# Moving loads across the stage boundaries of a four-stage kernel, and an eviction to a later place on ScalarE

## The chip, the cores and the metric

One core of a Trainium2 chip runs the whole program. The metric is the device time of one launch in microseconds, the median of several runs. The profiled execution is a run of its own with its own time.

## What is computed

Input x is 16 images of 64 x 64 pixels with 96 channels, float32. There are two layers.

```
# layer 0
x = x + conv(group_norm(x))     # per image: upsample by 2 (FFT), 96 -> 384 channels,
                                # quadratic polynomial, 384 -> 96, low-pass, every second pixel
# layer 1, tokens t = x as (16, 4096, 96)
h = relu(bn(layer_norm(t) @ w1.T))               # 96 -> 192 channels
X = fft(h, axis=tokens)
xr = relu(X.real*diag(r) - X.imag*diag(i) + rb)
xi = relu(X.imag*diag(r) + X.real*diag(i) + ib)
t = t + bn(ifft(xr + 1j*xi).real @ w2.T)
t = t + ffn(layer_norm(t))                       # 96 -> 384 -> 96, values rounded to 8 bits before each product
```

The Fourier transform of 4096 tokens is done as two short transforms, one along the 64 rows and one along the 64 columns of an image, as matrix products.

## The kernel before

The program is four blocks, one after the other. Each has one instruction list per engine (TensorE, ScalarE, VectorE, GpSimd, and SyncE, called SP, which issues every DMA). A block ends in a barrier of all engines. Inside a block everything is ordered by semaphores; the order of each engine's list is written out by hand. Images are handled in eight pairs.

**Image layer** (`conv_layer`). It leaves its result t1 in DRAM. The last part of each image goes a long way: VectorE copies a strip u (`keep_down`, L736), SP sends it to a DRAM buffer zt (`send`), loads it back transposed as z (in the tile `wide`), TensorE multiplies it with `down_h` (24 matmuls, `rows_down`, L1060 for the last image), VectorE adds that to the residual `res`, and SP stores `res` to t1. For the last image, z's last piece, these matmuls, additions (`residual`, L1180) and stores (`store_last`, L915) are done in the next block.

**Row stage** (`attention_rows`). It works through 64 units of 8 token columns each, 16 units for each of four values of q. Per unit: statistics on VectorE (`stats`, L1140), their root on GpSimd, normalise on VectorE (L1155), transpose on TensorE (L1013), copy on ScalarE, projection (L1025), relu, row transform (L1042), and two copies into a store buffer `seg`, the first by ScalarE (L1107), the second by VectorE (L1162). SP stores it with four DMAs (`store`, L931). There are four such buffers, so the copy of unit g + 4 waits for the store of unit g. SP's list before is: the last send of u, one load of tokens (768 KB), seven constants of this stage (`PRE`, L937; the last two are gamma and beta, each 97 x 192, read from one row and repeated over 97 partitions), the last z, seven more token loads, 32 constants of the two later stages (`next_constants`, L944: `fwd` and `back` of 2,112 KB each, and 30 small ones), `store_last`, and then the stores with a load for the next q after every even unit. VectorE's list begins with statistics of unit 0, a wait for all of `PRE`, the fold of gamma and beta into w1 (L1189 to L1194), statistics of unit 1, four of the six residual additions, the normalise of unit 0, the other two additions, statistics of unit 2.

**Column stage** (`attention_columns`). It goes over 33 frequency bins in five groups of 7 or 6 bins per pair of images; 40 groups in all, each of three chunks of channels (u = 0, 1, 2). Per chunk: TensorE makes the spectrum in PSUM (`frequencies`, L1389), ScalarE runs three activations of it (`spectrum`: a2 L1467, b L1469, e L1471) and later a fourth (`negative`), VectorE combines them (L1552 and following). Per group: two narrow products on TensorE (`narrow`, L1404, L1410) whose results ScalarE evicts (`keep_narrow`, L1490), then four inverse transforms (`columns`, L1427). VectorE copies the first two of them (`keep_columns`, L1599), between its own operations in chunk 0, ScalarE the other two (L1501) in chunk 1. The function `between(k)` in ScalarE's list says where these evictions stand: `between(0)` is called between a2 and b, `between(1)` between b and e. The narrow evictions stand at `between(0)` in chunks 0 and 2. TensorE's second narrow product waits for the first eviction, and its third and fourth inverse transform wait for VectorE's first and second copy.

**Last layer** (`finish`). It works through 64 units again. SP loads column results `cols` (four DMAs) and the token rows t (one DMA of 768 KB, L1745) for each of eight parts: u = 0 or 1, four parts each. TensorE adds both in PSUM (`back`, L1832: row transform plus identity times t), ScalarE copies it out (L1912), VectorE makes statistics (L1982). Before the steady loop VectorE does the statistics of seven tiles and normalises three. t of u = 0 is loaded into the tile `wide`, which the column stage uses for its results until its end.

Of the kernel before, what the change touches and what calls it, by code (L numbers as in the profile page):

```python
# [5 lines left out]
F32 = mybir.dt.float32  # L6
# [7 lines left out]
IMAGES, SIDE, C = 16, 64, 96  # L14
PAIRS = IMAGES // 2
# [15 lines left out]
RB = 4  # L31
# [90 lines left out]
def conv_layer(nc, x, w, k, t1, zt, inv1, inv2, kept):  # L122
# [32 lines left out]
    with ctx:  # L155
# [100 lines left out]
        def _(sp):  # L256
# [86 lines left out]
            all_images(sp, image)  # L343

# [448 lines left out]
def attention_rows(nc, x, w, k, t1, zt, inv1, kept, sent, rows_out, next_constants, next_loaded):  # L793
# [19 lines left out]
    with ctx:  # L813
# [36 lines left out]
        t_loaded = [[sem(f"t_loaded{u}_{part}") for part in range(PARTS)] for u in range(U)]  # L850
        stats_ready = sem("stats_ready")
# [21 lines left out]
        def _(sp):  # L873
# [17 lines left out]
            def send_last():  # L891

                x = ND - 1
                for rp in range(2):
                    at = RB * C * (2 * (x % 2) + rp)
                    sp.dma_start(zt[x // 2, :, at:at + RB * C], u_tile[SIDE * rp:SIDE * (rp + 1), x % US, :])\
                        .then_inc(sent["u_sent"], 16)

# [35 lines left out]
            send_last()  # L934
            load(0, 0, 0)
            for tile, source in PRE:
                sp.dma_start(tile, source).then_inc(loaded, 16)  # L937
            load_last_z()
# [4 lines left out]
            for tile, source in next_constants:  # L943
                sp.dma_start(tile, source, allow_slow_non_contiguous=True).then_inc(next_loaded, 16)  # L944
            for piece in range(RPIECES):
                store_last(piece)
            for q in range(PAIRS // U - 1):
                for g in range(UNITS):
                    store(q, g)
                    if g % 2 == 0:  # L950
                        load_next(q, g // 2 // PARTS, g // 2 % PARTS)
            for g in range(UNITS):
                store(PAIRS // U - 1, g)
# [172 lines left out]
        def _(dve):  # L1126
            dve.sem_inc(odd_kept, 1)

            def stats(q, n, b):

                u, part, j = place(n)
                if b == 0 and j == 0:
                    dve.wait_ge(t_loaded[u][part], 16 * (q + n // UNITS) + 16)
                if b == 0:
                    dve.wait_ge(rooted, UNITS * q + n + 1)

                    dve.sem_inc(begun, 1)
                for w_ in range(TR_W):
                    at = C * (2 * TR_W * (2 * part + j) + TR_W * b + w_)
                    last = nc.vector.bn_stats(st[:, n % 2, TR_W * b + w_, :, :], t[:, u, at:at + C])  # L1140
                last.then_inc(stats_ready, 1)
# [88 lines left out]
def attention_columns(nc, held, fwd, back, held_loaded, held_count, kept, inv2, rows_in, cols_out):  # L1230
# [37 lines left out]
    with ctx:  # L1268
# [41 lines left out]
        def _(sp):  # L1310
# [40 lines left out]
            for G in range(2, GROUPS_ + 2):  # L1351
                if G < NB:
                    load_next(PAIRS // U - 1, G)
                store(PAIRS // U - 1, G - 2)
# [94 lines left out]
        def _(act):  # L1449
# [9 lines left out]
            def spectrum(it, c, between):  # L1459

                n, u = KB[c // CHUNKS % NB], c % CHUNKS
                count = STEPS * it + c
                act.wait_ge(x_full, count + 1)

                act.wait_ge(taken, count + 1)
                real, imag = halves(c)
                nc.scalar.activation(a2[:, c % 2, 0:n, :], real, ACT.Identity, bias=rb2[:, u:u + 1], scale=r2[:, u:u + 1])  # L1467
                between(0)
                nc.scalar.activation(b[:, c % 2, 0:n, :], imag, ACT.Abs, scale=i_[:, u:u + 1]).then_inc(b_ready, 1)  # L1469
                between(1)  # L1470
                nc.scalar.activation(e[:, c % 2, 0:n, :], real, ACT.Identity, bias=ib[:, u:u + 1], scale=i_[:, u:u + 1])\  # L1471
                    .then_inc(e_ready, 1)

# [31 lines left out]
            def step(it, c, more, first):  # L1505
# [3 lines left out]
                def between(k):  # L1509

                    if u == 0 and k == 0 and 0 <= G - 2 and (more or G - 2 < GROUPS_):
                        keep_narrow(it, G - 2, 1)
                    if u == 1 and 0 <= G - 2 and (more or G - 2 < GROUPS_):
                        keep_columns(it, G - 2, k + 2)
                    if u == 2 and k == 0 and 0 <= G - 1 and (more or G - 1 < GROUPS_):
                        keep_narrow(it, G - 1, 0)

                if c < STEPS or more:
                    spectrum(it, c, between)
                else:  # L1520
                    between(0)
                    between(1)
                if c and (c - 1 < STEPS or more):
                    negative(it, c - 1)
# [110 lines left out]
def finish(nc, held, held_loaded, held_count, kept, t1, cols_in, out):  # L1635
# [16 lines left out]
    with ctx:  # L1652
# [13 lines left out]
        t = [kept["wide"], sb("t", [128, ROW])]  # L1666
# [25 lines left out]
        t_loaded = [[sem(f"t_loaded{u}_{part}") for part in range(PARTS)] for u in range(U)]  # L1692
# [39 lines left out]
        def _(sp):  # L1732
            def load(q, u, part):
# [10 lines left out]
                row = slice(C * at.start, C * at.stop)  # L1744
                sp.dma_start(t[u][:, row], t1[bass.ds(U * q + u, 1), :, row].rearrange("o p n -> (o p) n"))\  # L1745
# [347 lines left out]
def program(nc, x, w, k, out):  # L2093
# [4 lines left out]
    with ExitStack() as ctx:  # L2098
# [5 lines left out]
        last, last_pre = finish_constants(ctx, nc, w, k)  # L2104
        with ExitStack() as matrices:
# [6 lines left out]
            attention_columns(nc, middle, fwd, back, held_loaded, len(constants_), kept, inv2, rows, cols)  # L2112
        finish(nc, last, held_loaded, len(constants_), kept, t1, cols, out)
# [33 lines left out]
```

## Time and profile before

| | us |
|---|---|
| median of 3 runs (3239.25 to 3242.05) | 3241.73 |
| profiled execution, its own time | 3241.68 |
| its span, first to last instruction | 3238.9 |
| TensorE / VectorE / ScalarE busy | 93% / 65% / 61% of the span |
| image layer ends, row stage's SP begins | 1896.8 |
| row stage's last store issued, column stage's SP begins | 2284.1, 2287.0 |
| column stage's last store issued, last layer's SP begins | 2780.5, 2783.0 |

Times in a trace count from the span's start. In rows of engines and of SP the columns are start, length, engine, line, operation, tile written <- tile read, how many in the row, and in brackets the idle time before it with what ended it. A busy TensorE is not TensorE at its peak. "Issue" as a releaser means that the profile shows nothing that the engine waited for.

### The profile page before, as it was taken

What the parts mean: (1) busy time and instruction counts of PE and PEld (TensorE: products, weight loads), DVE (VectorE), ACT (ScalarE), POOL (GpSimd) and SP (SyncE); (2) the same over time, 40 slices, a digit from 0 to 9 for tenths busy, and PEclk for the clock granted to TensorE, in tenths of its full rate; (3) what the DMA queues carried; (4) which work ended last, traced back from release to release, by engine and by line L of the source; (5) the groups of instructions that cost most, each with busy time, mean ns of one, the idle gap of its engine ahead of it and who ended that gap; (6) DMA issues with size and microseconds to landing.
All of it is one profiled execution on the core that took longest, in us unless ns stands there. A gap on an engine that the chain in (4) does not pass through costs nothing. (4 is left out here: it accounts for less than half of the span.)

```text
span 3238.9 us, 102671 instructions
## 1 busy us (share of the span) xinstructions
PE 3019.5 (93%) x41592; PEld 2429.0 (75%) x41592; DVE 2102.3 (65%) x5527; ACT 1965.3 (61%) x3105; POOL 1217.6 (38%) x1693
## 2 busy tenths in 40 slices
PE   5999999999999999999999979999799999688886
PEld 5888888888888888888888856666688888444443
DVE  3645655645546556556555556777577778599997
ACT  3555555555555555555555535666577777499997
POOL 4533424424424334334333335666000000166665
PEclk9999999999999999999999989999899999899997
DMA  2425534534444454355245378775966664888772
GB/s 89 71 50 107 87 63 97 87 73 89 78 83 96 68 87 104 55 95 108 46 78 88 63 187 244 222 218 164 197 162 156 164 160 119 173 190 187 182 167 69
DMA packets 369532, 390.32 MB, mean 121 GB/s; under 512 B 193606, under 2 KB 333994, under 8 KB 368810
## 3 DMA queue, kind: packets, MB, share of 16 engines
q1 hardware_dynamic: 369066, 383.77, 53.7%
q8 instruction: 334, 5.47, 0.8%
q14 instruction: 132, 1.08, 0.1%
HBM read 220.09 MB, written 163.58 MB: 118 GB/s over the span
## 5 line engine op out<-in xcount | busy, mean ns | idle before, releaser
L716 DVE TENSOR_TENSOR c_s<-c_lin,c_ph 128x384 f32<-128x384 f32 x1152 | 638.4, 554 | 722.0 <-ACT c_lin L617 715.8
L617 ACT ACTIVATE c_lin<-c_ph,c_coef 128x384 f32<-128x384 f32 x1152 | 720.0, 670 | 461.0 <-PE c_ph L478 448.7
L492 PE MATMUL c_pv<-c_w,c_s 128*64 128x96 f32 x13824 | 656.0, 249 | 0.0
L492 PEld LDWEIGHTS c_pv<-c_w,c_s 128*64 128x64 f32 x13824 | 583.9, 137 | 95.9 <-issue 95.9
L389 POOL CAST c_x_hi<-c_xn 96x384 fp32r<-96x384 f32 x384 | 193.1, 503 | 1086.6 <-ACT c_xn L609 1084.6
L609 ACT ACTIVATE c_xn<-c_px,c_shift,c_rstd 96x384 f32<-96x384 f32 x384 | 254.3, 662 | 389.0 <-PE c_px L461 387.2
L473 PE MATMUL c_ph<-c_x_hi,c_w_hi 97*128 97x384 f32 x1152 | 429.7, 373 | 2.0 <-POOL c_x_hi L389 1.5
L391 POOL TENSOR_TENSOR c_x_lo<-c_xn,c_x_hi 96x384 fp32r<-96x384 f32 x384 | 385.3, 1003 | 30.8
L478 PE MATMUL c_ph<-c_x_lo,c_w_hi 97*128 97x384 f32 x1152 | 391.0, 339 | 0.1
L474 PE MATMUL c_ph<-c_x_hi,c_w_lo 97*128 97x384 f32 x1152 | 388.5, 337 | 0.0
L473 PEld LDWEIGHTS c_ph<-c_x_hi,c_w_hi 97*128 97x128 f32 x1152 | 216.4, 188 | 68.2 <-issue 25.7
L505 PE MATMUL c_pe<-c_v,c_down_w 128*64 128x192 f32 x2304 | 219.9, 326 | 1.1 <-DVE u L736 1.1
L1389 PE MATMUL m_px<-fwd,m_a 128*128 128x128 f32 x1584 | 202.3, 279 | 18.8 <-DMA m_a<-rows 15.0
L1801 POOL TENSOR_TENSOR f_tn<-f_tn,f_z 128x768 f32<-128x768 f32 x64 | 162.1, 2534 | 151.2 <-DVE f_z L2047 151.2
L474 PEld LDWEIGHTS c_ph<-c_x_hi,c_w_lo 97*128 97x128 f32 x1152 | 217.5, 189 | 0.0
L478 PEld LDWEIGHTS c_ph<-c_x_lo,c_w_hi 97*128 97x128 f32 x1152 | 217.0, 188 | 0.6 <-POOL c_x_lo L391 0.6
L1389 PEld LDWEIGHTS m_px<-fwd,m_a 128*128 128x128 f32 x1584 | 191.9, 193 | 24.7 <-issue 20.1
L725 DVE TENSOR_TENSOR c_v<-c_pv,c_const_v 128x288 f32<-128x288 f32 x384 | 173.7, 452 | 40.0 <-PE c_pv L492 40.0
L1784 POOL MEMSET f_power<- 128x16 f32 x1 | 0.1, 117 | 516.1 <-POOLq L1268 516.1
L1929 ACT ACTIVATE f_y<-f_pm 128x1536 f16<-128x1536 f32 x128 | 186.1, 1454 | 5.4 <-PE f_pm L1856 5.3
L1025 PE MATMUL r_ph<-r_w,r_tt 97*128 97x192 f32 x1024 | 188.4, 327 | 0.2 <-ACT r_tt L1092 0.2
L505 PEld LDWEIGHTS c_pe<-c_v,c_down_w 128*64 128x64 f32 x2304 | 153.8, 137 | 15.7 <-issue 1.3
(151 smaller groups left out, 5099.2 us busy)
## 6 DMA issues: line engine op xcount, KB each, us to landing
rows<-r_seg SPq DMA_DIRECT2D x256, 192.0 KB, 3.2
zt<-u SPq DMA_DIRECT2D x384, 96.0 KB, 2.2
wide<-zt SPq DMA_DIRECT2D x96, 384.0 KB, 6.4
m_a<-rows SPq DMA_DIRECT2D x96, 288.0 KB, 5.5
c_xl<-in_x SPq DMA_DIRECT2D x32, 768.0 KB, 5.2
res<-in_x SPq DMA_DIRECT2D x96, 256.0 KB, 4.3
t<-res SPq DMA_DIRECT2D x96, 256.0 KB, 3.1
r_t<-t SPq DMA_DIRECT2D x32, 768.0 KB, 6.0
```

The lines of the kernel that those rows point to most:

```text
L389: nc.gpsimd.tensor_copy(x_hi[0:C, i % XS, :], xn[0:C, i % 2, :]).then_inc(hi_ready, 1)
L391: nc.gpsimd.tensor_tensor(x_lo[0:C, i % XS, :], xn[0:C, i % 2, :], x_hi[0:C, i % XS, :].bitcast(F32), ALU.subtract).then_inc(lo_ready, 1)
L473: nc.tensor.matmul(out, w1_hi[:, chunk], x_hi[:, i % XS, :], start=True, stop=False)
L474: nc.tensor.matmul(out, w1_lo[:, chunk], x_hi[:, i % XS, :], start=False, stop=False)
L478: nc.tensor.matmul(out, w1_hi[:, chunk], x_lo[:, i % XS, :], start=False, stop=True).then_inc(h_full, 1)
L492: last = nc.tensor.matmul(pv[SIDE * half:SIDE * (half + 1), i % 2, C * j:C * (j + 1)], s[:, i % 2, m, at:at + SIDE], w2[:, m, :], start=(m ...
L505: last = nc.tensor.matmul(pe_[SIDE * (r % 2):SIDE * (r % 2 + 1), to:to + 2 * C], down_w[:, n, :], v[:, at:at + 2, j, :], start=(j == GRID ...
L609: nc.scalar.activation(xn[0:C, i % 2, :], px[0:C, i % 2, 0:BN], ACT.Identity, bias=shift[:, par, b:b + 1], scale=rstd[:, par, b:b + 1]).th ...
L617: nc.scalar.activation(lin[:, m, :], ph[:, m, 0:BN], ACT.Identity, bias=coef[:, m, 1:2], scale=coef[:, m, 2:3]).then_inc(lin_ready, 1)
L716: nc.vector.tensor_tensor(s[:, i % 2, m, :], lin[:, m, :], ph[:, m, 0:BN], ALU.mult).then_inc(h_free, 1)
L1025: last = nc.tensor.matmul(ph[:, i % 2, j // 2, at:at + CH], tt[:, i % 2, 128 * j:128 * (j + 1)], w1[:, :], start=True, stop=True)
L1389: last = nc.tensor.matmul(px[:, c % 2, bank, col:col + 128], a[:, slot(at), 128 * u:128 * (u + 1)], fwd[:, at, :], start=True, stop=True)
```

## The change

Four edits of order:

- The last image's last `send` goes from the head of the row stage's SP list to the end of the image layer's.
- The head of the row stage's SP list becomes: first half of the first token load, last z, second half of the load, the constants `PRE`, the other seven token loads. VectorE waits for the first half by a semaphore of its own. The 32 constants of later stages go behind the stores of units 5 (`fwd`), 9 (`back`) and 13 (the 30 others) of q = 0.
- In the column stage the narrow evictions go to `between(2)`, a new call behind e. The evictions of chunk 1 keep their places.
- The token rows of the last layer's u = 0 get a tile `first_t` of their own instead of `wide`; their four first loads are issued by SP in the column stage's last pass, ahead of the stores of groups 3 to 6. In the last layer `wide` serves u = 1.

```diff
@@ conv_layer, sync
             all_images(sp, image)
+            send(PAIRS - 1, 1, ND - 1)
@@ attention_rows, sync
-            send_last()
-            load(0, 0, 0)
+            for j, done in ((0, t_first), (1, t_loaded[0][0])):
+                at = slice(2 * TR_W * C * j, 2 * TR_W * C * (j + 1))
+                sp.dma_start(t[:, 0, at], t1[0, :, at]).then_inc(done, 16)
+                if j == 0:
+                    load_last_z()
             for tile, source in PRE:
                 sp.dma_start(tile, source).then_inc(loaded, 16)
-            load_last_z()
             for u in range(U):
                 for part in range(PARTS):
                     if u or part:
                         load(0, u, part)
-            for tile, source in next_constants:
-                sp.dma_start(tile, source, allow_slow_non_contiguous=True).then_inc(next_loaded, 16)
+            def load_constants(some):
+
+                for tile, source in some:
+                    sp.dma_start(tile, source, allow_slow_non_contiguous=True).then_inc(next_loaded, 16)
...
                     store(q, g)
                     if g % 2 == 0:
                         load_next(q, g // 2 // PARTS, g // 2 % PARTS)
+                    if q == 0 and g in (5, 9, 13):
+                        load_constants(next_constants[g // 4 - 1:g // 4] if g < 13 else next_constants[2:])
@@ attention_rows, vector, stats
-                if b == 0 and j == 0:
+                if b == 0 and q == 0 and n == 0:
+                    dve.wait_ge(t_first, 16)
+                elif b == 0 and (j == 0 or q == 0 and n == 1):
                     dve.wait_ge(t_loaded[u][part], 16 * (q + n // UNITS) + 16)
@@ attention_columns, sync, last pass
                 if G < NB:
                     load_next(PAIRS // U - 1, G)
+                if NB <= G < NB + PARTS:
+                    row = slice(ROW // PARTS * (G - NB), ROW // PARTS * (G - NB + 1))
+                    sp.dma_start(first_t[:, row], t1[0, :, row]).then_inc(first_loaded[G - NB], 16)
                 store(PAIRS // U - 1, G - 2)
@@ attention_columns, scalar
                 nc.scalar.activation(e[:, c % 2, 0:n, :], real, ACT.Identity, bias=ib[:, u:u + 1], scale=i_[:, u:u + 1])\
                     .then_inc(e_ready, 1)
+                between(2)
...
-                    if u == 0 and k == 0 and 0 <= G - 2 and (more or G - 2 < GROUPS_):
+                    if u == 0 and k == 2 and 0 <= G - 2 and (more or G - 2 < GROUPS_):
                         keep_narrow(it, G - 2, 1)
-                    if u == 1 and 0 <= G - 2 and (more or G - 2 < GROUPS_):
+                    if u == 1 and k < 2 and 0 <= G - 2 and (more or G - 2 < GROUPS_):
                         keep_columns(it, G - 2, k + 2)
-                    if u == 2 and k == 0 and 0 <= G - 1 and (more or G - 1 < GROUPS_):
+                    if u == 2 and k == 2 and 0 <= G - 1 and (more or G - 1 < GROUPS_):
                         keep_narrow(it, G - 1, 0)
@@ finish
-        t = [kept["wide"], sb("t", [128, ROW])]
+        t = [first_t, kept["wide"]]
...
+                if u == 0 and q == 0:
+                    return
                 sp.dma_start(t[u][:, row], t1[bass.ds(U * q + u, 1), :, row].rearrange("o p n -> (o p) n"))\
                     .then_inc(t_loaded[u][part], 16)
```

## Rows read from the trace of the kernel before

**Rows 1.** TensorE's waits, 2310 to 2764 us: total, times, longest.

```profile
PE m_pq L1427 <- issue: 16.2, 46, 0.6
```

**Rows 2.** Busy time in a stretch: length, each engine's busy time, clock, DMA.

```profile
3000.00:3100.00 100.00, 82.66 (x838) 45.37 (x838) 100.00 (x383) 95.99 (x110) 62.86 (x24) 1.00 0.81 190
```

**Rows 3.** Waits of the engines, 1896 to 1960 us.

```profile
PE r_ph L1060 <- DMA wide<-zt: 20.0, 1, 20.0
DVE r_gamma L1189 <- DMA r_beta<-in_L_attn_bn_beta: 9.5, 1, 9.5
DVE res L1180 <- PE r_ph L1060: 3.7, 4, 1.6
```

**Rows 4.** Timeline of SP's queue, start of the row stage.

```profile
1896.84 1.08 SPq L896 DMA_DIRECT2D zt<-u  x2
...
1901.50 0.64 SPq L937 DMA_DIRECT2D r_beta<-in_L_attn_bn_beta  x1
1902.25 3.93 SPq L905 DMA_DIRECT2D wide<-zt  x1
```

**Rows 5.** The page's DMA issues: times, KB each, us to landing.

```profile
zt<-u SPq DMA_DIRECT2D x384, 96.0 KB, 2.2
wide<-zt SPq DMA_DIRECT2D x96, 384.0 KB, 6.4
```

**Rows 6.** Timeline of VectorE, start of the row stage.

```profile
1913.63 0.36 DVE L1189 TENSOR_TENSOR r_gamma<-r_gamma,inv 97x192 f32<-97x192 f32 x1 [9.47 <-DMA r_beta<-in_L_attn_bn_beta]
...
1922.53 2.00 DVE L1155 TENSOR_SCALAR r_xh<-r_t,r_mean,r_rstd 128x96 f32<-128x96 f32 x8
...
1933.63 0.96 DVE L1162 COPY r_seg<-r_pf 128x768 f32<-128x768 f32 x1 [0.50 <-PE r_pf L1042]
```

**Rows 7.** A stretch in the start of the row stage, columns as above.

```profile
1903.00:1906.00 3.00, 0.00 (x0) 0.00 (x0) 1.16 (x8) 0.00 (x0) 1.33 (x8) 0.50 0.07 15
```

**Rows 8.** Timeline of ScalarE, first copy of unit 4.

```profile
1960.66 0.81 ACT L1107 ACTIVATE r_seg<-r_pf 128x768 f32<-128x768 f32 x1 [8.30 <-DMA rows<-r_seg]
```

**Rows 9.** Timeline of TensorE: projections around the stall.

```profile
1952.73 1.47 PE L1025 MATMUL r_ph<-r_w,r_tt 97*128 97x192 f32 x8
...
1967.19 1.47 PE L1025 MATMUL r_ph<-r_w,r_tt 97*128 97x192 f32 x8
...
1969.87 1.47 PE L1025 MATMUL r_ph<-r_w,r_tt 97*128 97x192 f32 x8
```

**Rows 10.** Timeline of SP's queue: small constants, then residual stores.

```profile
1914.64 0.44 SPq L944 DMA_DIRECT2D m_gamma<-in_L_attn_bn_gamma  x1
...
1937.85 0.60 SPq L944 DMA_DIRECT2D m_i<-in_L_attn_i  x1
...
1949.69 4.54 SPq L915 DMA_DIRECT2D t<-res  x6
```

**Rows 11.** A stretch in which one token load moves alone.

```profile
2789.00:2790.00 1.00, 0.00 (x0) 0.00 (x0) 0.00 (x0) 0.00 (x0) 0.00 (x0) 0.50 1.01 416
```

**Rows 12.** Timeline of ScalarE in the column stage, a third chunk.

```profile
2411.62 0.81 ACT L1490 ACTIVATE m_g<-m_pw 128x768 f32<-128x768 f32 x1 [1.64 <-PE m_pw L1410]
```

**Rows 13.** Timeline of VectorE, the same group and the next chunk.

```profile
2412.94 0.56 DVE L1552 SCALAR_TENSOR_TENSOR m_top<-m_a,m_b 128x384 f32<-128x384 f32 x1 [1.82 <-ACT m_b L1469]
...
2418.01 0.54 DVE L1599 COPY wide<-m_pq 128x384 f32<-128x384 f32 x1
```

**Rows 14.** Timeline of TensorE, the inverse transform behind that copy.

```profile
2418.65 0.56 PE L1427 MATMUL m_pq<-m_g,back 128*128 128x192 f32 x2 [0.49 <-issue]
```

**Rows 15.** Timeline of TensorE, start of the last layer.

```profile
2791.33 1.56 PE L1832 MATMUL f_po<-f_cols,f_row_back 64*64 64x384 f32 x8 [12.16 <-DMA wide<-t]
...
2811.67 1.56 PE L1832 MATMUL f_po<-f_cols,f_row_back 64*64 64x384 f32 x8 [3.77 <-DMA wide<-t]
```

**Rows 16.** Timeline of VectorE: seventh tile, first operation of the loop.

```profile
2815.47 1.38 DVE L1982 BATCH_NORM_STATS2 f_st<-f_tn 128x6 f32<-128x96 f32 x8 [1.73 <-ACT f_tn L1912]
...
2820.33 1.27 DVE L2027 TENSOR_SCALAR f_y<-f_y,f_b1q 128x1024 f16<-128x1024 f16 x3 [1.57 <-ACT f_y L1929]
```

More of the change, by code:

```diff
@@ L850, in attention_rows @@
         t_loaded = [[sem(f"t_loaded{u}_{part}") for part in range(PARTS)] for u in range(U)]
+        t_first = sem("t_first")
         stats_ready = sem("stats_ready")
@@ L889, in load_next @@
                 load(q + 1, u, part)
[L891 to L897, printed above, removed]
             def load_last_z():
@@ L1227, in column_constants, with attention_columns @@
     return t, pre
-def attention_columns(nc, held, fwd, back, held_loaded, held_count, kept, inv2, rows_in, cols_out):
+def attention_columns(nc, held, fwd, back, held_loaded, held_count, kept, inv2, rows_in, cols_out, t1, first_t, first_loaded):
     KB = [7, 7, 7, 6, 6]
@@ L1522, in step @@
                     between(1)
+                    between(2)
                 if c and (c - 1 < STEPS or more):
@@ L1632, in finish_constants, with finish @@
     return t, pre
-def finish(nc, held, held_loaded, held_count, kept, t1, cols_in, out):
+def finish(nc, held, held_loaded, held_count, kept, first_t, first_loaded, t1, cols_in, out):
     PART_W = SIDE // PARTS
@@ L1690, in finish @@
         begun = sem("begun")
-        t_loaded = [[sem(f"t_loaded{u}_{part}") for part in range(PARTS)] for u in range(U)]
+        t_loaded = [first_loaded, [sem(f"t_loaded1_{part}") for part in range(PARTS)]]
         cols_loaded = [[sem(f"cols_loaded{u}_{part}") for part in range(PARTS)] for u in range(U)]
@@ L2104, in program @@
         last, last_pre = finish_constants(ctx, nc, w, k)
+        first_t = ctx.enter_context(nc.sbuf_tensor("first_t", [128, ROW], F32))
+        first_loaded = [nc.alloc_semaphore(f"first_loaded{part}") for part in range(PARTS)]
         with ExitStack() as matrices:
@@ L2111, in program @@
             attention_rows(nc, x, w, k, t1, zt, inv1, kept, sent, rows, constants_, held_loaded)
-            attention_columns(nc, middle, fwd, back, held_loaded, len(constants_), kept, inv2, rows, cols)
-        finish(nc, last, held_loaded, len(constants_), kept, t1, cols, out)
+            attention_columns(nc, middle, fwd, back, held_loaded, len(constants_), kept, inv2, rows, cols,
+                              t1, first_t, first_loaded)
+        finish(nc, last, held_loaded, len(constants_), kept, first_t, first_loaded, t1, cols, out)
 TRANSPOSED = ["L0_conv_W1", "L0_conv_W2", "L1_attn_w1", "L1_attn_w2", "L1_ffn_W1", "L1_ffn_W2"]
```

## The prediction

> **What bounds the kernel now.** I read four views: the share of busy time by stretch, the waits, the engines' timelines around each stage's first work, and the DMA queue of SyncE (SP), which issues every transfer. The kernel is four stages in a row: image layer, row stage (from about 1897 us), column stage (2287 to 2781), last layer (from 2783). The column stage is bound by TensorE: in 454 us its waits are almost all one row, 16.2 us in 46 pieces ahead of the inverse transform's matmuls [rows 1]. The last layer is bound by VectorE, 100 of 100 us busy [rows 2]. So in the one only what fills TensorE's gaps counts, and in the other only the moment at which VectorE's steady loop begins. The start of the row stage is bound by transfers: TensorE waits 20.0 us for the last piece of z, and VectorE 9.5 us for the constant beta, and 3.7 us for TensorE [rows 3]. A stall 30 us later is the other loss there.
>
> **Start of the row stage.** The sends of u (two issues, from 1896.84) move into the image block, whose last copy ends about 1896.6. They leave some 0.2 us earlier, but SP now reaches the barrier 1.1 us later, so the next block starts about 1.1 us later and the first token load leaves at 1898.0 as before. The z load is no longer behind nine DMAs. It waits only for the second send: about 1897.2 and 2.2 us to land [rows 4, 5], so it leaves at 1899.4 instead of 1902.25. Usual landing is 6.4 us [rows 5]; here it took 13.5 because of what lay ahead of it. So z is there at 1905.8, and TensorE's 24 residual matmuls (8 us) end at about 1914, not 1923.
>
> That isn't yet a gain, since VectorE's order puts the fold of gamma and beta and the second tile's statistics ahead of the residual additions. The fold started at 1913.63, 12.1 us after beta's issue [rows 4, 6]. Between 1903 and 1906 us the DMA share is 0.07, about one engine in sixteen, at 15 GB/s [rows 7]. Gamma and beta are 97 x 192 floats, 74.5 KB each, so 149 KB / 15 GB/s = 9.9 us: I read this as both going through one engine, one after the other. Now z and half of the token load pass through this engine ahead of them. I put z's data at 1905, the half load and the small constants at 1906.5, then 9.9 us and a landing of about 1 us: fold at 1917.5, 3.9 us LATER than now. What VectorE gets back is the 3.7 us that it waited for TensorE's residual sums. So the first normalise, now at 1922.53 [rows 6], stays within a few tenths. Bounds: if the constants are only delayed by their issue (1.7 us), 2 us are gained; if they come behind z's whole landing and more, 3 us are lost.
>
> The Trainium skill (DMA: Bandwidth & Descriptors, section "Why a DMA increments its semaphore by 16 and not by 1") says that a transfer runs on the largest number of engines up to 16 that divides its outer sizes, which for 97 rows is one. It speaks against this part of the change: by it the start gains nothing; if these two loads were spread over all engines, the fold would be ready at about 1908 and the start would gain about 9 us.
>
> A cost is new: TensorE idles from 1914 to 1924 instead of running into the steady work. At the stall at 1953 ScalarE waited 8.3 us and TensorE lost 9.1 [rows 8, 9], its first group after the gap running at the low clock level. Part of such a loss hides here behind VectorE. I take +1.0 us (0 to 2.5).
>
> **The stall at 1953.** SP issued all 32 constants of the later stages before any row store: m_gamma at 1914.64 to the first residual store at 1949.69 [rows 10]. The first stores landed so late that ScalarE waited 8.30 us for a free store buffer [rows 8]. On TensorE, two steps of 2.68 us took 14.46 us (1952.73 to 1967.19): 9.10 us lost [rows 9]. The constants now go behind the stores of units 5, 9 and 13, so this stall goes: **-9.1**. The two 2.1 MB matrices, one every four units (21.4 us), cost SP one issue each. They take about 5.2 us of all DMA engines at the 416 GB/s of [rows 11], inside a store's slack: from unit 0's second copy (end 1934.59, [rows 6]) to the wanted buffer (1960.66 less 8.30 [rows 8]) are 17.8 us, while a store needs 6.4 (1954.23 to 1960.66 [rows 8, 10]).
>
> The other 30 constants all sit behind store 13, with stores 14 and following queued behind them. The last 19 took 11.84 us before (1937.85 to 1949.69 [rows 10]), 0.62 each, so 30 take 18.7 us. Counting from unit 13's copy: 2.5 for store 13, 18.7, then 6.4 for store 14 gives 27.6 us. The buffer is wanted at 5.4 + 17.8 = 23.2 us. A new ScalarE wait of 4.4 us is left, at unit 18. At the 0.54 us of the sends [rows 4] it would be 1.9 us. Bounds: nothing, if the issues or the landing are a little shorter still; about 20 us if they crawl at the old 35 us for 30, which had about 10 MB of transfers in front of it. The near rows are the two uncongested ones, and I take the middle: **+3.0**.
>
> **Column stage.** On ScalarE the narrow eviction stands between the first and the second of three activations. It waits for TensorE (1.64 us idle at 2411.62 [rows 12]) while the other two, whose input is there, queue behind it, and VectorE waits 1.82 us for the second [rows 13]. VectorE's copy of the inverse result comes late by this, ends at 2418.55, and TensorE's next matmuls start 0.1 us later after a 0.49 us gap [rows 13, 14]. With the eviction third, VectorE's first chunk work starts about 1.8 us earlier. In the next chunk it would be about 0.65 us earlier, after ScalarE's remaining waits, and the copy's end moves to about 2417.9. That is more than the gap of 0.49, and the average gap is 16.2 / 46 = 0.35. The later eviction itself keeps its start in the third chunk: the two activations, shorter each than its own 0.81 us, fit into the 1.64 idle, and it still starts when TensorE is done. In the first chunk it ends some 0.5 us later, about 2 us before its reader. Nothing else bounds TensorE there, so I take all of the 16.2 us: **-16.2** (bounds -8, where half of the gaps reopen behind another wait, and -17.5).
>
> **Last layer.** TensorE's first matmuls wait for the token rows, behind the column data [rows 15]. Four of them (u = 0) are now loaded into a buffer of their own in the last column pass, where TensorE has other work; each puts 0.5 us of SP issue ahead of a column store, hidden by buffers reused five groups later. What goes: one load of 786 KB at 416 GB/s, 1.9 us [rows 11], before the first matmul. Then the fourth part, awaited at 2811.67 [rows 15], arrives by three more such loads earlier, so VectorE's 1.73 us for the seventh tile and its 1.57 us for ScalarE before the loop [rows 16] go too. Sum 1.9 + 1.7 + 1.6: **-5.2** (-3 to -6.5). From there VectorE is the bound, so all of it reaches the end.
>
> **Sum.** 0 + 1.0 - 9.1 + 3.0 - 16.2 - 5.2 = -26.5 us. The profiled run took 3241.7 us (span 3238.9 and 2.8 around it) and the median of the runs is the same, so 3215 us.
>
> **Rivals.** (a) Constants of the row stage not delayed by z: the start is 8 to 9 us earlier, 3206. For it: the old issue order alone explains part of the 12 us. Against it: the 0.07 share. Chance 0.10. (b) The column gaps only half close, as ScalarE's evictions of the inverse result then come last: 3223. For it: their idle is short and several engines are within 0.5 us of each other. Chance 0.15. (c) The 30 constants crawl, a stall of 15 us or more: about 3228. Against it: nothing large is in front of them now. Chance 0.07. (d) Slower than before: the eviction in third place comes after TensorE wants it. TensorE's second narrow product waits for the first eviction and has about 0.5 us to spare. Past that every microsecond costs 40 groups, and beyond 1.2 us late it outweighs all the rest: at 1.5 us, +40 against -10, 3270. Against it: the 1.64 us idle. Chance 0.03. (e) The moves do nothing, the gaps having another cause: 3240. Chance 0.02. The forecast has the other 0.63, with a range of its own of 3209 to 3221.
>
> **Numbers.** The range 3205 to 3229 takes in (a), (b) and most of (c). About 0.2% (6.5 us) is what a measurement here can tell from no change. Faster by more: 0.94; within: 0.03; slower: 0.03.
>
> **What would show it.** TensorE's residual matmuls at about 1906 and its first transpose at 1923 to 1925; fold on VectorE at about 1917. No wait of ScalarE at unit 4, one of 0 to 5 us near unit 18. The 16.2 us row near 0, and the column stage some 16 us shorter. First matmul of the last layer about 10 us after the last column matmul instead of 12, and VectorE's loop 5 us earlier counted from that point. I am wrong if the fold is ready before 1912, if the stall of unit 18 is above 8 us, or if the 16.2 us come back under another releaser.

## The result and the profile after

The changed kernel takes 3195.36 us (median of four runs, 3194.08 to 3200.67); the kernel before, on the same chip, 3241.27 us (3239.25 to 3242.05). The ratio is 0.9863, with a 95% interval of 0.9849 to 0.9877: 46 us less, where 26.5 were forecast and the range ended at 3205. The direction was right, the size was not.

The two profiled executions have spans of 3238.9 and 3197.9 us; the second one's own time, 3200.67 us, is the longest of its four, so the profiles show 41.0 us of the 46. Marks that are starts of matmuls cut this difference into stretches. "Row" goes from the image layer's last inverse matmul to the first spectrum matmul of the column stage, "column" from there to the last inverse matmul, "last" from there to the end.

```
us                before    after    difference    forecast
image layer       1895.5   1894.0      -1.5            0
row                399.9    398.7      -1.2         -5.1
column             483.3    448.8     -34.5        -16.2
last               460.2    456.4      -3.8         -5.2
```

The first line is no effect of the change: this mark lies between 1892.0 and 1896.4 us in the profiles of this study, with no order by kernel.

**Column stage.** TensorE's waits, 2300 to 2728 us: the row of [rows 1] is gone and nothing has come in its place.

```profile
PE m_px L1395 <- issue: 2.4, 2, 2.0
PE m_px L1395 <- DVE m_plus L1569: 2.1, 2, 1.2
PE m_pw L1416 <- issue: 2.0, 1, 2.0
```

That would be 16.2 us, and the stage is 34.5 shorter. Where the other half was, the busy times of the same 400 us show (length, busy time and count of each engine, clock, DMA). First before, then after:

```profile
2300.00:2700.00 400.00, 378.48 (x5280) 340.33 (x5280) 317.28 (x581) 292.41 (x539) 0.00 (x0) 1.00 0.74 168
```

```profile
2300.00:2700.00 400.00, 393.46 (x5728) 366.89 (x5727) 341.16 (x629) 313.44 (x583) 0.00 (x0) 1.00 0.79 182
```

TensorE does 8.5% more matmuls in the same time, though its busy time rises by 4.0% only. The work of before would take 400 x 5280 / 5728 = 368.7 us at the new rate, 31.3 less. The idle time that the profile shows fell by 15.0. The rest is in the busy time itself: 71.7 ns per matmul before, 68.7 after, at full clock in both and the same shapes. The timeline shows how. Here are two stretches of TensorE with the same work, a group of six bins, before and after:

```profile
2404.53 1.50 PE L1389 MATMUL m_px<-fwd,m_a 128*128 128x128 f32 x12
2406.27 1.55 PE L1427 MATMUL m_pq<-m_g,back 128*128 128x192 f32 x6 [0.24 <-issue]
2407.66 1.50 PE L1389 MATMUL m_px<-fwd,m_a 128*128 128x128 f32 x12
```

```profile
2494.87 1.50 PE L1395 MATMUL m_px<-fwd,m_a 128*128 128x128 f32 x12
2496.20 1.14 PE L1433 MATMUL m_pq<-m_g,back 128*128 128x192 f32 x6
2497.18 1.50 PE L1395 MATMUL m_px<-fwd,m_a 128*128 128x128 f32 x12
```

Read the starts, not the idle in brackets. Twelve spectrum matmuls take 1.33 us from their start to the next one's start when nothing stops them (0.111 each), and took 1.74 before: a stop of 0.41, shown as 0.24. Six inverse matmuls take 0.98 (0.163 each) and took 1.39: again 0.41, of which the view shows nothing. The reason is in the second column: the twelve are drawn 1.50 us long where the next starts after 1.33. The drawn end of a matmul lies about 0.17 us behind the point at which the next one could start, so each stop loses that much of itself, and one shorter than that is not seen. (The stop inside the six leaves 0.10 us of idle, too little for the view to show.) The Trainium skill (Perfetto Trace Analysis, section "Tensor Engine Instruction (MATMUL, LD_WEIGHTS)") states that the end of a TensorE record is estimated, from the size of the instruction and a delay of the memory, and not observed. The trace agrees with this: matmuls of one shape are nearly all drawn equally long (0.275 us for 128x128) and overlap the next by about 0.17.

In the third chunk VectorE no longer waits for the second activation (1.82 us in [rows 13]), and the inverse transform runs as one piece, with no gap as in [rows 14]. VectorE, TensorE and ScalarE of the changed kernel, one place in each:

```profile
2414.03 0.61 DVE L1560 SCALAR_TENSOR_TENSOR m_top<-m_a,m_b 128x448 f32<-128x448 f32 x1
```

```profile
2409.23 0.82 PE L1433 MATMUL m_pq<-m_g,back 128*128 128x192 f32 x4
2409.88 1.72 PE L1395 MATMUL m_px<-fwd,m_a 128*128 128x128 f32 x14
```

```profile
2414.07 0.81 ACT L1497 ACTIVATE m_g<-m_pw 128x768 f32<-128x768 f32 x1
```

The last is the eviction of [rows 12]: it has no wait at all now.

**Start of the row stage.** TensorE's timeline, then VectorE's, then SP's queue, then the stretch that answers to [rows 7]:

```profile
1904.55 6.84 PE L1061 MATMUL r_ph<-wide,down_h 96*64 96x512 f32 x16 [10.24 <-DMA wide<-zt]
...
1919.28 1.91 PE L1014 MATMUL r_pt<-r_ident,r_xh 128*96 128x128 f32 x8 [6.17 <-DVE r_xh L1158]
```

```profile
1912.99 0.36 DVE L1192 TENSOR_TENSOR r_gamma<-r_gamma,inv 97x192 f32<-97x192 f32 x1 [10.65 <-DMA r_beta<-in_L_attn_bn_beta]
```

```profile
1897.90 0.31 SPq L899 DMA_DIRECT2D wide<-zt  x1
...
1901.68 0.24 SPq L934 DMA_DIRECT2D r_gamma<-in_L_attn_bn_gamma  x1
```

```profile
1906.00:1908.00 2.00, 2.00 (x6) 0.47 (x4) 0.00 (x0) 0.00 (x0) 0.47 (x1) 0.50 0.07 22
```

Counted from the start of the image layer's last matmul (1895.5 before, 1894.0 after), z lands as forecast, at 10.6 us for 10.3. The fold comes at 19.0 us, which is 0.9 later than before and not 3.9. VectorE's 3.7 us [rows 3] are gone, and the first normalise starts 3.2 us earlier.

**The stalls.** A table of ScalarE's first store copy of several units, in us from the image layer's last inverse matmul, shows the whole stage. An undisturbed unit takes 5.36 us.

```
unit              0     3     5     9    13    17    19    22    63
before         35.5  51.6  71.4  92.9 114.3 135.7 146.5 162.5 383.2
after          33.1  49.2  59.9  81.3 104.5 126.0 140.6 161.8 382.2
```

The lead of 2.4 us at unit 0 grows to 11.5 at unit 5, the 9.1 of the stall of [rows 8, 9], and by unit 22 nearly all of it is lost. At unit 18 ScalarE waits for a store buffer, as forecast. ScalarE, TensorE and SP there:

```profile
2028.33 0.81 ACT L1108 ACTIVATE r_seg<-r_pf 128x768 f32<-128x768 f32 x1 [3.11 <-DMA rows<-r_seg]
```

```profile
2025.58 1.47 PE L1026 MATMUL r_ph<-r_w,r_tt 97*128 97x192 f32 x8
2029.24 0.88 PE L1043 MATMUL r_pf<-r_h,r_row_fwd 64*64 64x384 f32 x8 [2.19 <-issue]
...
2030.55 2.77 PE L1026 MATMUL r_ph<-r_w,r_tt 97*128 97x192 f32 x8
...
2034.83 1.47 PE L1026 MATMUL r_ph<-r_w,r_tt 97*128 97x192 f32 x8
```

```profile
2004.82 0.68 SPq L942 DMA_DIRECT2D m_gamma<-in_L_attn_bn_gamma  x1
...
2022.39 2.94 SPq L925 DMA_DIRECT2D rows<-r_seg  x4
```

Two projection steps of 2.68 us took 9.25: 3.9 us lost, 3.0 forecast; the thirty issues took 17.6 us, 18.7 forecast. But the table has a further loss at unit 22, with two smaller ones at units 10 and 13. TensorE, and the stretch around it:

```profile
2045.55 0.33 PE L1026 MATMUL r_ph<-r_w,r_tt 97*128 97x192 f32 x1
2047.83 2.40 PE L1026 MATMUL r_ph<-r_w,r_tt 97*128 97x192 f32 x7 [1.96 <-issue]
```

```profile
2046.00:2048.00 2.00, 0.17 (x1) 0.17 (x1) 0.74 (x5) 0.57 (x2) 1.47 (x7) 0.89 1.03 356
2048.00:2050.00 2.00, 2.00 (x7) 1.72 (x6) 0.00 (x0) 0.00 (x0) 1.21 (x1) 0.50 1.05 330
```

TensorE stops between the first and the second of eight matmuls with the same operands, so no other engine can be what it waits for, and the view names none ("issue"). The DMA engines are full (share 1.03), since SP catches up the stores delayed at unit 18. The stop of 1.96 us is followed by some 6 us at the low clock, and the unit loses 5.2 us in all. Units 10 and 13 lose 0.4 and 1.3.

**Last layer.** TensorE's first matmul now waits for the column data, 10.07 us against 12.16 in [rows 15]; then its clock stays low for 19 us from that first matmul on, where before it rose after 3. So VectorE's loop [rows 16] begins 40.1 us after the last inverse matmul; before it was 41.6.

```profile
2751.95 1.56 PE L1842 MATMUL f_po<-f_cols,f_row_back 64*64 64x384 f32 x8 [10.07 <-DMA f_cols<-cols]
```

```profile
2763.50:2765.50 2.00, 1.76 (x12) 0.88 (x16) 1.48 (x9) 0.10 (x1) 1.75 (x1) 0.50 1.34 183
```

```profile
2781.53 1.28 DVE L2037 TENSOR_SCALAR f_y<-f_y,f_b1q 128x1024 f16<-128x1024 f16 x3 [1.31 <-ACT f_y L1939]
```

### The profile page after: what moved, and what is told of

It reads as the page before. It is cut to its first block and busy times, and to the rows that moved or that the text cites. A ratio compares the mean times of both kernels' runs of the same rounds, so it can differ in the third digit from the quotient of the medians.

```text
span 3197.9 us, 102673 instructions
## 1 busy us (share of the span) xinstructions
PE 3008.4 (94%) x41592; PEld 2429.9 (76%) x41592; DVE 2098.5 (66%) x5527; ACT 1962.1 (61%) x3105; POOL 1218.2 (38%) x1693
## 3 DMA queue, kind: packets, MB, share of 16 engines
q8 instruction: 334, 5.47, 0.7%
q14 instruction: 132, 1.08, 0.1%
## 5 line engine op out<-in xcount | busy, mean ns | idle before, releaser
L1395 PEld LDWEIGHTS m_px<-fwd,m_a 128*128 128x128 f32 x1584 | 191.9, 193 | 26.7 <-issue 22.2
L1026 PEld LDWEIGHTS r_ph<-r_w,r_tt 97*128 97x128 f32 x1024 | 167.8, 194 | 4.9 <-issue 4.7
```

The lines of the kernel that those rows point to most:

```text
L1026: last = nc.tensor.matmul(ph[:, i % 2, j // 2, at:at + CH], tt[:, i % 2, 128 * j:128 * (j + 1)], w1[:, :], start=True, stop=True)
L1395: last = nc.tensor.matmul(px[:, c % 2, bank, col:col + 128], a[:, slot(at), 128 * u:128 * (u + 1)], fwd[:, at, :], start=True, stop=True)
```

## The experiments

Twelve runs, each timed against the kernel before on its own chip.

**One part alone, four kernels, each from the kernel before.** First the eviction:

```
-  if u == 0 and k == 0 and ...: keep_narrow(it, G - 2, 1)
+  if u == 0 and k == 2 and ...: keep_narrow(it, G - 2, 1)
-  if u == 2 and k == 0 and ...: keep_narrow(it, G - 1, 0)
+  if u == 2 and k == 2 and ...: keep_narrow(it, G - 1, 0)
```

> The kernel before with the eviction move alone. Theory A (a stop of TensorE costs more than the idle time shown, because the modelled end of the last matmul covers part of it): 33 to 36 us less than before, a column stage (first spectrum matmul to last inverse matmul) of about 449 us instead of 483.8, and a group of 7 bins at 10.6 us instead of 11.6. Theory B (the shown idle is the cost, and the rest came from the other edits, such as the lighter DMA traffic): 16 to 18 us less.

Measured: 3206.45 us, ratio 0.9889 (0.9875 to 0.9902), 34 to 36 us less. The column stage takes 449.0 us, the row stage 399.4. That is theory A. So the move of the narrow evictions alone makes three quarters of the whole gain, with all transfers as before.

The early send of u, z ahead of the constants and the first token load in halves:

```
-  send_last(); load(0, 0, 0); <constants>; load_last_z()
+  <first half>; load_last_z(); <second half>; <constants>
```

> The kernel before with the new head of the row stage alone (send in the image block, half loads, z first), the 32 constants left in front of the stores. Theory A (gamma and beta go through one DMA engine one after the other and fix the fold): z lands 10 us earlier and the fold about 1 us later, measured from the image layer's last matmul; the first transposes come about 3 us earlier, and with the low clock in front of them the gain is 2 to 3 us; it may be eaten by the stall of ScalarE, whose stores wait behind the constants. Theory B (the prediction's): fold 3.9 us later, nothing gained, time within 2 us of before or 1 us more.

Measured: 3239.06 us, 0.9995 (0.9986 to 1.0004). Unit 0's copy comes at 32.1 us for 35.5, 3.4 earlier, and the stall behind the 32 constants takes most of it back, as unit 5's copy comes only 0.7 earlier: ScalarE waits 10.34 us instead of 8.30. The fold is 0.7 us later than before. All this is theory A.

```profile
1957.53 0.81 ACT L1103 ACTIVATE r_seg<-r_pf 128x768 f32<-128x768 f32 x1 [10.34 <-DMA rows<-r_seg]
```

The constants between later stores:

```
-  for tile, source in next_constants: <load>     # ahead of all stores
+  if q == 0 and g in (5, 9, 13): load_constants(...)
```

> The kernel before with the 32 constants moved behind the stores of units 5, 9 and 13. Theory A (the wait at unit 4 goes, one of 3 to 4 us comes at unit 18, and in the catch-up of the stores TensorE's instruction fetch is delayed): the stall of 9.1 us is gone, TensorE loses 3 to 5 us at unit 18 and up to 6 us more in pauses inside a projection while the DMA share is near 1; in all 0 to 5 us less than before. Theory B (the prediction's, no fetch pauses): 6 us less.

Measured: 3241.69 us, 1.0002 (0.9994 to 1.0011). The stall at unit 4 is gone (62.5 us at unit 5 for 71.4) and all of it comes back: unit 22 is at 163.0 us for 162.5. ScalarE's wait at unit 18 is 4.66 us, and units 10, 13 and 22 lose 0.6, 1.3 and 1.0 us inside a projection. That is theory A's course of things, with nothing left of its 0 to 5 us.

```profile
2030.68 0.81 ACT L1112 ACTIVATE r_seg<-r_pf 128x768 f32<-128x768 f32 x1 [4.66 <-DMA rows<-r_seg]
```

The first token rows loaded in the column stage:

```
+  sp.dma_start(first_t[:, row], t1[0, :, row])   # behind four column loads
-  t = [kept["wide"], sb("t", [128, ROW])]
+  t = [first_t, kept["wide"]]
```

> The kernel before with the token rows of the last layer's first images loaded in the column stage. Theory A (part of the gain is lost since TensorE stays at the low clock level through the seven first tiles): 3 to 4 us less, the first matmul of the last layer 10 us after the last one of the column stage instead of 12. Theory B (the prediction's): 5.2 us less, VectorE's loop begins 36 us after the last column matmul instead of 41.

Measured: 3237.04 us, 0.9989 (0.998 to 0.9998), 3.5 us less. The stretch from the last inverse matmul to the end is 457.0 us, and VectorE's loop begins 39.9 us after that matmul, not 36: theory A. The four ratios multiply to 0.9875, some 40 us less; all together gave 0.9863 and 0.9867, the same within the intervals.

**The start and the constants again.** The changed kernel unaltered:

> The changed kernel once more, as the base of the three next to it. 0.986 of before. Its first profiled run had a pause of TensorE of about 5 us (with the low clock after it) inside a projection at 2046, while the stores caught up; if that pause comes in some executions only, this one has it shorter (e3_consts had 1.0 us there), and the row stage is 3 to 5 us shorter than in the first trace.

Measured: 3199.71 us, 0.9867 (0.9852 to 0.9882). The wait at unit 18 is 5.23 us here and the pause at unit 22 1.13, so these two change from execution to execution. The row stage is 2.0 us shorter than in the first trace, where 3 to 5 were expected. Then gamma and beta as 96 rows and one row:

```
-  (gamma[:, :], wide("gamma"))                   # 97 rows
+  (gamma[0:C, :], wide("gamma")), (gamma[C:C + 1, :], line("gamma"))
```

> The changed kernel with gamma and beta loaded as 96 rows plus 1 row each, instead of 97 rows. Theory A (97 rows go through one DMA engine, 96 through sixteen): the fold starts at about 1905 instead of 1913, TensorE's residual matmuls run on into the first transposes without falling to the low clock, first transposes at about 1913, in all 6 to 9 us less than the changed kernel. Theory B (the constants are late for another reason, for instance because every small load takes its time in the queue): fold within 2 us of 1913 and no gain.

Measured: 3195.95 us, 0.9859 (0.9844 to 0.9873). VectorE's fold follows gamma's issue (1903.86) by 5.6 us, not 11.3, and the stretch in which the DMA engines were nearly idle is full:

```profile
1909.51 0.36 DVE L1193 TENSOR_TENSOR r_gamma<-r_gamma,inv 97x192 f32<-97x192 f32 x1 [4.35 <-DMA r_beta<-in_L_attn_bn_beta]
```

```profile
1906.00:1908.00 2.00, 0.72 (x2) 0.30 (x4) 0.00 (x0) 0.00 (x0) 1.43 (x7) 0.50 0.99 259
```

The rule of the Trainium skill (DMA: Bandwidth & Descriptors, section "Why a DMA increments its semaphore by 16 and not by 1") that the prediction weighed is borne out: 97 rows move at the share of one engine (0.07 of sixteen), and as 96 rows and one they find the engines nearly full (0.99). Unit 0's copy comes at 26.7 us, 5.6 earlier than in the unaltered kernel (about 9 was the prediction's estimate by that rule). By unit 22 only 1.5 us of it is left, and the time is 3.8 us less, within the intervals, where theory A wanted 6 to 9. The thirty small constants, five behind each of units 10 to 15:

```
-  if q == 0 and g == 13: load_constants(next_constants[2:])
+  if q == 0 and 10 <= g < 16: load_constants(<five of them>)
```

> The changed kernel with the 30 small constants behind the stores of units 10 to 15, five each, instead of all behind unit 13. Theory A (the wait at unit 18 is SP's list): no ScalarE wait for a store near unit 18, 4 us less, and since nothing has to catch up, the pauses inside projections stay under 2 us each; in all 4 to 8 us less than the changed kernel. Theory B (the wait comes from the transfers themselves, whenever they are issued): the same loss, spread over more units.

Measured: 3197.1 us, 0.9857 (0.9841 to 0.9874). ScalarE has no wait for a buffer any more, but TensorE still pauses 1.68 us at unit 22. Against the unaltered kernel that is 2.6 us less, within the intervals, where 4 to 8 were expected. Both edits together:

> The changed kernel with both edits of e6_split and e7_spread. If their causes are separate, the two gains add: 10 to 16 us less than the changed kernel, about 0.982 of before.

Measured: 3187.02 us, 0.9833 (0.9818 to 0.9848), 12.7 us less than the unaltered kernel, as expected (10 to 16), and more than the 3.8 and 2.6 of the two edits alone. With the table of unit times each loss can be seen in its place:

```
unit              0     3     5     9    13    17    19    22    63   lost 9 to 22
early z alone  32.1  48.2  70.7  92.6 114.0 135.5 146.2 162.3 382.5            0.0
consts alone   35.7  51.8  62.5  83.9 107.3 128.8 145.9 163.0 383.4            9.4
after, again   32.3  48.4  59.1  80.5 102.8 124.2 142.0 159.3 380.0            9.1
split          26.7  42.7  53.5  74.9 100.0 121.4 136.2 157.8 377.3           13.2
spread         33.8  49.9  60.6  82.0 104.9 126.3 137.1 156.6 377.2            4.9
both           26.7  42.7  53.5  74.9  98.3 119.8 130.5 147.0 367.2            2.4
quarters       27.0  43.0  53.8  75.2  96.6 118.1 128.8 144.9 367.1            0.0
```

The last column is what the 13 units from 9 to 22 took beyond 13 times 5.36 us; the kernel before has 0.0 there, the changed one 10.8 in its first profile. Of the 5.6 us that "split" wins at the start, 4.1 go in this stretch; with the small constants spread it keeps them.

**The two halves of the eviction move.** From the kernel before, the first chunk's eviction alone:

```
-  if u == 0 and k == 0 and ...: keep_narrow(it, G - 2, 1)
+  if u == 0 and k == 2 and ...: keep_narrow(it, G - 2, 1)
```

> The kernel before with the narrow eviction moved behind ScalarE's third activation in the first chunk of a group alone; the third chunk keeps the old place. Theory H (each stop of TensorE costs about 0.16 us more than the trace shows, and the stops hang on how late VectorE's copy and ScalarE's activations are): a group of seven bins has a shown gap in both chunks' neighbourhood, so one half of the edit gives a part of the 35 us of the whole, 10 to 20 us, 3222 to 3232 us, and the row of waits ahead of the inverse matmuls shrinks from 16.2 us to 4 to 10. Theory S (the 35 us come from the first chunk alone, where the activations stood behind a wait of 1.64 us for TensorE): 30 us or more, 3211 us or less. If all comes from the third chunk: 3240.

The third chunk's alone:

```
-  if u == 2 and k == 0 and ...: keep_narrow(it, G - 1, 0)
+  if u == 2 and k == 2 and ...: keep_narrow(it, G - 1, 0)
```

> The counterpart: the eviction is moved in the third chunk of a group alone. Theory H: 5 to 20 us faster, 3222 to 3237 us, and its gain and that of the first chunk alone sum to no more than the 35 us of both. Theory S: no change, 3241 us, as the eviction here comes behind TensorE either way.

Measured: the first chunk alone 3224.69 us, 0.9943 (0.9929 to 0.9958), column stage 469.1 us; the third alone 3241.31, 0.9999 (0.999 to 1.0009), 484.3 us. Together they gave 34 to 36, more than the 16 and 0 by themselves. Theory H was right for the first and wrong for the second, theory S the other way round. H's bound for the sum (no more than the 35 of both) held, but nothing foretold that the whole would be twice its parts. With the first chunk's eviction alone moved, TensorE's row of waits shrinks from 16.2 us to

```profile
PE m_pq L1427 <- issue: 9.7, 23, 0.7
```

so 6.5 us less are shown and 16 gained, again more than the view has. With the third alone moved it stays at 16.0 us. VectorE's timeline with the third chunk's eviction alone moved shows why:

```profile
2416.20 0.63 DVE L1554 SCALAR_TENSOR_TENSOR m_top<-m_a,m_b 128x448 f32<-128x448 f32 x1 [2.19 <-ACT m_b L1469]
```

The wait for the second activation did not go, it moved on by one chunk: there the smaller eviction, still in second place, now waits 0.71 us for TensorE instead of 0.19, and VectorE 2.19 instead of 0.15. With one eviction out of the way the engines run ahead only as far as the next one in their path.

Both evictions one place later only, behind the second activation:

```
-  if u == 0 and k == 0 and ...: keep_narrow(it, G - 2, 1)   # and for u == 2
+  if u == 0 and k == 1 and ...: keep_narrow(it, G - 2, 1)
```

> The kernel before with the narrow eviction behind the second of the three activations in both chunks, halfway between the two kernels. Theory H: VectorE waited for the second activation, which is now in time, and the third is late only by what the eviction takes, 0.81 us and the rest of its wait; most of the 35 us come, 20 to 35, 3207 to 3222 us. Rival: VectorE then waits for the third as it did for the second, and half or less comes, 3225 to 3240 us.

Measured: 3222.71 us, 0.9938 (0.9923 to 0.9953), column stage 465.9 us: half of the gain. VectorE's waits, 2330 to 2700 us, sum to 68.9 us, 76.6 in the kernel before, and now stand ahead of its second operation, for the third activation:

```profile
DVE m_minus L1557 <- ACT m_e L1471: 66.5, 92, 3.1
DVE m_top L1554 <- ACT m_b L1469: 2.4, 8, 1.2
```

That is the rival's mechanism, at a time between both ranges. In the changed kernel the same two waits sum to 46.9 us.

**The matrices in pieces.** From "both", the two 2.1 MB matrices in four pieces each, one behind every second store, and the thirty small ones after them:

```
+  if n % 2 and 3 <= n < 19: load_constants(<one quarter of fwd or back>)
+  if n % 2 and 19 <= n < 31: load_constants(<five small ones>)
```

> The changed kernel with gamma and beta loaded as 96 and 1 rows and with the thirty small constants five at a time (as in the fastest one so far, 3187.0 us), and with the two 2.1 MB matrices in four pieces each, one behind every second store from unit 3 to unit 17; the small constants follow from unit 19 to 29. Theory F (the pauses of TensorE inside a projection at units 10, 13 and 22, 0.4, 1.6 and 0.8 us there, are its next instructions that come late while the DMA engines are full): with no load above 0.6 MB in front of them the pauses at 10 and 13 go, 2 to 3 us, 3184 us. Rival (they hang on the place in the program and not on transfers): they stay as they are, 3187 us. If a piece between stores delays a store past its 17 us of slack, a wait of ScalarE comes back and it is slower, 3190 us or more.

Measured: 3185.06 us, 0.9823 (0.9808 to 0.9837), the lowest ratio of all, though within the interval of "both". TensorE at unit 13 in "both", then in this kernel:

```profile
1987.12 0.82 PE L1029 MATMUL r_ph<-r_w,r_tt 97*128 97x192 f32 x4
...
1989.39 0.81 PE L1029 MATMUL r_ph<-r_w,r_tt 97*128 97x192 f32 x4 [1.46 <-issue]
```

```profile
1983.77 1.47 PE L1030 MATMUL r_ph<-r_w,r_tt 97*128 97x192 f32 x8
1986.45 1.47 PE L1030 MATMUL r_ph<-r_w,r_tt 97*128 97x192 f32 x8
1989.13 1.47 PE L1030 MATMUL r_ph<-r_w,r_tt 97*128 97x192 f32 x8
```

The pauses at units 10, 13 and 22 are gone (96.6 and 144.9 us in the table for 98.3 and 147.0), and two new ones of 0.6 and 1.3 us stand at units 28 and 34, so that the row stage as a whole is no shorter (384.3 us for 383.9).

What comes late is, by the DMA packets of the traces, TensorE's own instructions. The profile's page lists two DMA queues of kind "instruction", 5.47 and 1.08 MB, and the traces have each of their packets. In the row stage one of 16 KB lands for every 119 matmuls, and all these pauses stand a multiple of 119 matmuls apart, whatever the kernel: at unit 22 behind the first matmul of a projection in six executions of five kernels. None of the matmuls at the three places waits for a semaphore. All nineteen pauses (17 at units 10, 13 and 22, two in this kernel) end 1.24 to 1.50 us after such a packet has landed. In the 25 cases without a pause at the three places it had landed 1.42 to 2.95 us ahead, all but one 1.7 or more. So the place in the program, the rival, says where TensorE can pause, and the transfers say whether it does. What makes the packet late is less sure. In the 2 or 4 us around the pauses at units 10, 13 and 22 the DMA share was between 0.7 and 1.1, but just ahead of the one at unit 34 it was not:

```profile
2096.00:2098.00 2.00, 2.00 (x18) 1.45 (x11) 1.31 (x3) 1.26 (x2) 1.74 (x2) 1.00 0.56 184
```

This run also moves the small constants, so it does not show that the size of the pieces alone took the pauses away.

## Why the prediction was wrong, step by step

- **Start of the row stage (0, and +1.0).** It was -2.4. z's early landing and the 3.7 us given back by VectorE were right. The step "the fold comes 3.9 us later" failed: 0.9. The traces have the DMA packets of gamma and beta, 194 rows of 768 bytes. Counted from the image layer's last matmul their row began at 11.3 us, where the prediction's 1906.5 means 11.0, and 4.2 later than before (7.1). So z and the half load did pass ahead of them. What was mis-sized is the term behind it, 9.9 us for both at the 15 GB/s of [rows 7]: they took 7.0 us, a steady 29 rows per us or 22 GB/s, against 10.3 in the kernel before, whose rate was uneven and fell to 7 rows per us while z's packets ran among them. The bound "2 us gained" came in size but not for its reason, which is luck. The +1.0 for the low clock was 0.7 here (transposes 3.1 us earlier, unit 0's copy 2.4), nothing in the second execution and 1.3 in "spread".
- **The stall at 1953 (-9.1).** Right.
- **The wait at unit 18 (+3.0).** 3.9 in the profiled run and 7.0 in the second execution, both within the bounds of 0 and 20. What was missing is the step behind it, what is late next once the stall is over. SP then issues the delayed stores as fast as it can, the DMA engines are full, TensorE's instructions come late, and its pauses at units 10, 13 and 22 cost 6.9 us that no term had. Start and constants together were forecast at -5.1 and came to -1.2.
- **Column stage (-16.2).** -34.5. The chain was right: the activations stand behind an eviction that waits for TensorE, VectorE's copy comes late by it, and TensorE stops for that copy. It was told of the third chunk, though, and that eviction alone gave nothing (run e10_chunk2), the first chunk's alone 16 us; the whole came only with both. The term was mis-sized by its first sentence, "I take all of the 16.2 us": it took the shown idle for the whole of what TensorE loses. It is the idle beyond the drawn end of a matmul, which lies 0.17 us late, and stops below that have no row at all. Of about 31 us in 400, 15.0 were shown and 16 hidden in busy time. The upper bound of -17.5 rested on the same reading, and so the range missed too.
- **Last layer (-5.2).** -3.8 in the profiled pair. Over all profiles of this study the stretch from the last inverse matmul to the end is 457.6 to 460.2 us without this part (seven profiles, mean 459.3) and 456.4 to 457.8 with it (seven, mean 457.2): -2.1. Of the three terms the first (1.9, the load of 786 KB) is what came. The step "from there VectorE is the bound, so all of it reaches the end" failed: in "spread", "both" and "quarters" the loop began 37.1 to 37.3 us after the last inverse matmul, not at 40, and the rest took 420.3 to 420.7 us, not 416.3 to 417.4. In these three VectorE was busy for 58.5 of the loop's first 60 us instead of 59.9, and its waits for ScalarE's f_y, nearly all at the layer's end, sum to 16.1 to 16.4 us instead of 13.0 to 13.4. So VectorE is the bound in the middle of the layer but not at both of its ends. Why the clock rises after 7 us in some executions of this layer and after 19 in others stays open; no run was made on it.
- **Rivals.** (b), (c), (d) and (e) did not come; (d) had its place right, as ScalarE is the engine that decides, but the eviction had room. (a) came by less than a third in size, 2.4 us of its 8 to 9, but not as told, since the constants were delayed by z. Of the signs named as proof of an error none came; what failed of the other signs are the fold, the column stage "some 16 us shorter" and the loop 5 us earlier.

With -34.5 for the column term and the terms as forecast for the rest, the sum would be 3197; in the profiled pair the misses at the start, in the pauses and in the last layer, and the 1.5 us of the image layer, leave 4 of these 45 us.

## What to carry to other kernels

What a pipelined engine loses by short stops is read from start to start, against the pitch of an undisturbed stretch, and not from the idle in the view: count the matmuls in a long stretch and compare with the pitch. An eviction in the middle of a chain on ScalarE makes all behind it wait for TensorE; move every such eviction, since here one alone gave 16 us or nothing and both gave 34 to 36. Spread constants over a stage in small pieces, since a burst of transfers cost three times here: its own issues, the stores behind it, and pauses of TensorE, whose own instructions came late.

## What the runs showed of the hardware

- Matmuls of 128x192 start every 0.163 us and are drawn 0.326 long; the profile's idle leaves out about 0.17 us of each stop, and all of a shorter one.
- TensorE paused 0.1 to 2.4 us between two matmuls of one run, at places a multiple of 119 matmuls apart, each time until 1.24 to 1.50 us after a 16 KB packet of kind "instruction" had landed. With pieces of 0.5 MB in place of loads of 2.1 MB, and the small constants later, the pauses at units 10, 13 and 22 went.
- After such a stop of 1.96 us the granted clock fell to 0.50, the 1.2 GHz level, for some 6 us, after one of 1.68 us for some 3, after one of 1.13 us not at all. The unit with it lost 5.2, 3.5 and 1.3 us.
- A load of 97 rows kept a DMA share of 0.07 at 22 GB/s; as 96 rows and one, gamma and beta were folded 5.7 us earlier, counted from gamma's issue.
